# A recommendation model on one core: the second row fetcher takes seven columns, the dense layers come first, and the last tile is worked in units of 32 samples

## The edit

- ScalarE's queue fetches seven columns (tiles 2, 4, 6, 8, 10, 12, 14) instead of five, 64 rows a tile (32, 12, 12 and 8) instead of 44; none is issued ahead of the first tile.
- The two dense layers run for all 2048 samples at the start, in four steps of 512, before the first tile's work on ScalarE and TensorE; before, they ran batch by batch.
- The last two tiles are one batch instead of two.
- The last tile comes in four units of 32 samples: each gathered column holds four fields, one for each quarter of the partitions. Each unit has its own transposes, copies and round of products.
- The last batch's top layer runs in two parts: 160 columns (tile 14 and the first unit) after the first unit, and 96 after the last.

```diff
-BATCHES = [(0, 4), (4, 8), (8, 12), (12, 14), (14, 15), (15, 16)]
+BATCHES = [(0, 4), (4, 8), (8, 12), (12, 14), (14, 16)]
+DENSE = BATCH // BANK
-ACT_TILES = (3, 6, 9, 12, 14)
+ACT_TILES = (2, 4, 6, 8, 10, 12, 14)
-FIRST_ROWS, AFTER_FIRST_CHUNK, AFTER_CHUNKS, BETWEEN_ROUNDS = 24, 26, 10, 8
+AFTER_FIRST_CHUNK, AFTER_CHUNKS, AFTER_ROUND = 32, 12, (12, 8)
@@ GpSimd, last tile
-            for c, (f0, f1) in enumerate(LAST_CHUNKS):
-                if c == 1:
+            for n in range(UNITS):
+                if n == 2:
                     pool.wait_ge(chunk_transposed[1], LAST)
-                for f in range(f0, f1):
-                    gather(LAST, f, last_gathered[c])
+                for col in UNIT_COLS[n]:
+                    gather(LAST, col, unit_gathered[n])
@@ ScalarE
-            fetch_some(FIRST_ROWS)
+            dense_batch(0)
+            for k in range(DENSE):
+                hidden_relu(k)
+                if k + 1 < DENSE:
+                    dense_batch(k + 1)
+                dense_out_relu(k)
+
             for t in range(LAST):
                 n = batch_of[t]
-                first = t == BATCHES[n][0]
+                first = t == BATCHES[n][0] and n > 0
                 odd_fields(0, t)
+                dense_slots(t)
                 if first:
-                    dense_batch(n)
-                dense_slots(t)
-                if first and n > 0:
                     top_relu(n - 1)
                 fetch_some(AFTER_FIRST_CHUNK)
                 odd_fields(1, t)
-                if first and n > 0:
+                if first:
                     store_scores(n - 1)
                 fetch_some(AFTER_CHUNKS)
-                gram_round(0, t)
-                if first:
-                    hidden_relu(n)
-                fetch_some(BETWEEN_ROUNDS)
-                gram_round(1, t)
-                if first:
-                    dense_out_relu(n)
+                for r in range(ROUNDS if t < LAST - 1 else FINE_ROUNDS):
+                    gram_round(r, t)
+                    if r < ROUNDS:
+                        fetch_some(AFTER_ROUND[r])
...
+            t = LAST
+            odd_unit(0)
             dense_slots(t)
+            gram_round(0, t)
+            part_relu(0)
+            odd_unit(1)
+            gram_round(1, t)
+            store_part(0)
+            odd_unit(2)
+            gram_round(2, t)
+            odd_unit(3)
+            gram_round(3, t)
+            part_relu(1)
+            store_part(1)
@@ TensorE
+            for k in range(DENSE):
+                hidden_layer(k)
+                dense_out_layer(k)
+
             for t in range(LAST):
                 n = batch_of[t]
-                first = t == BATCHES[n][0]
+                first = t == BATCHES[n][0] and n > 0
                 transpose_chunk(t, 0)
-                if first and n > 0:
+                if first:
                     top_layer(n - 1)
                 transpose_chunk(t, 1)
-                if first and n > 0:
+                if first:
                     score(n - 1)
-                gram_round(t, 0)
-                if first:
-                    hidden_layer(n)
-                gram_round(t, 1)
-                if first:
-                    dense_out_layer(n)
+                if t < LAST - 1:
+                    gram_round(t, 0)
+                    gram_round(t, 1)
+                else:
+                    for r in range(FINE_ROUNDS):
+                        fine_round(t, r)
...
+            transpose_unit(0)
+            fine_round(LAST, 0)
+            for m in range(2):
+                top_part(m, 0)
+            transpose_unit(1)
+            fine_round(LAST, 1)
+            score_part(0)
+            for n in range(2, UNITS):
+                transpose_unit(n)
+                fine_round(LAST, n)
+            for m in range(2):
+                top_part(m, 1)
+            score_part(1)
```

More of the change, by code:

```diff
@@ L15 @@
 HALF = P // 2
-UNITS = 2
-UNIT = HALF // UNITS
+UNITS = 4
+UNIT = P // UNITS
+SIDE = UNIT // 2
+COLS = FIELDS // UNITS
+SHARED = UNITS * COLS
 GROUPS = HALF // GROUP
@@ L26 @@
 LAST = TILES - 1
-LAST_CHUNKS = [(0, 8), (8, 16), (16, 24), (24, 26)]
-LAST_ROUNDS = 4
-LAST_RG = GROUPS // LAST_ROUNDS
-BATCHES = [(0, 4), (4, 8), (8, 12), (12, 14), (14, 15), (15, 16)]
+PAIR = 2 * COLS + 1
+UNIT_COLS = [[PAIR * (n // 2) + (COLS + 1) * (n % 2) + g for g in range(COLS + 1 - n % 2)] for n in range(UNITS)]
+LATE = 3 * UNIT
+EARLY = 2 * P - LATE
+FINE_ROUNDS = UNITS
+FINE_RG = GROUPS // FINE_ROUNDS
+BATCHES = [(0, 4), (4, 8), (8, 12), (12, 14), (14, 16)]
+DENSE = BATCH // BANK
 WIDE = 4
@@ L88, in rec_kernel @@
         price_bc = sb("price_bc", [P, BATCH])
[L89 to L91 removed]
+        dense = sb("dense", [D, BANK])
+        hidden = sb("hidden", [BM1, BANK])
+        dense_out = sb("dense_out", [BM2, BATCH])
         top = [sb(f"top{m}", [P, WIDE * P]) for m in range(2)]
@@ L121, in rec_kernel @@
         chunk_gathered = [sem(f"chunk_gathered{c}") for c in range(NC)]
-        last_gathered = [sem(f"last_gathered{c}") for c in range(len(LAST_CHUNKS))]
+        unit_gathered = [sem(f"unit_gathered{n}") for n in range(UNITS)]
         chunk_transposed = [sem(f"chunk_transposed{c}") for c in range(NC)]
-        last_transposed = sem("last_transposed")
+        unit_transposed = sem("unit_transposed")
         trans_evac_dve = sem("trans_evac_dve")
@@ L136, in rec_kernel @@
         top_summed = [sem(f"top_summed{m}") for m in range(2)]
-        top_made = sem("top_made")
+        top_made = [sem(f"top_made{m}") for m in range(2)]
         score_summed = sem("score_summed")
@@ L197, in evacuate_chunk, with evacuate_unit, evacuate_shared, last_part @@
             return last
[L199 to L211, removed]
-            return last
+        def evacuate_unit(copy, n, kk):
+            src = ps_trans[D * kk:D * (kk + 1), BANK * (n % 2):BANK * (n % 2) + COLS // 2 * P]
+            src = src.rearrange("p (m q h b) -> p h m q b", m=COLS // 2, q=UNITS, h=2)
+            for h in range(2):
+                dst = feats[D * h:D * (h + 1), SIDE * n:SIDE * (n + 1), 1:1 + SHARED]
+                dst = dst.rearrange("p b (m k q) -> p k m q b", m=COLS // 2, k=2, q=UNITS)
+                last = copy(dst[:, kk], src[:, h])
+            return last
+        def evacuate_shared(copy, n):
+            at = BANK * (n % 2) + COLS // 2 * P
+            src = ps_trans[0:D, at:at + P].rearrange("p (w e h b) -> p h w e b", w=2, e=2, h=2)
+            for h in range(2):
+                dst = feats[D * h:D * (h + 1), SIDE * n:SIDE * (n + 2), SLOTS - 2:SLOTS]
+                last = copy(dst.rearrange("p (w b) e -> p w e b", w=2), src[:, h])
+            return last
+        last_batch = batch_of[LAST]
+        def last_part(m, late):
+            if not late:
+                return slice(0, EARLY), ps_mlp[m][:, 0:EARLY]
+            return slice(EARLY, 2 * P), ps_trans[:, BANK * m:BANK * m + LATE]
         block = ctx.enter_context(nc.Block())
@@ L227, in _ @@
                     fetch_rows(sp, "sp_row", t, SP_FIELD, n * P, p0, REGS, sp_fetched[n])
-            sp.wait_ge(score_stored, len(BATCHES))
-            sp.dma_start(out.rearrange("(o b) -> o b", o=1), scores[:, :]).then_inc(out_written, 16)
-            sp.wait_ge(out_written, 16)
+            for late in range(2):
+                part = slice(BATCH - LATE, BATCH) if late else slice(0, BATCH - LATE)
+                sp.wait_ge(score_stored, len(BATCHES) + late)
+                sp.dma_start(out.rearrange("(o b) -> o b", o=1)[:, part], scores[:, part]).then_inc(out_written, 16)
+            sp.wait_ge(out_written, 16 * 2)
         @block.gpsimd
@@ L339, in top_relu, with part_relu @@
                 nc.scalar.activation(top[0][:, 0:width(n)], ps_mlp[0][:, 0:width(n)], ACT.Relu, bias=const(BT1))\
-                    .then_inc(top_made, 1)
+                    .then_inc(top_made[0], 1)
+            def part_relu(late):
+                part, sums = last_part(0, late)
+                act.wait_ge(top_summed[0], last_batch + 1 + late)
+                nc.scalar.activation(top[0][:, part], sums, ACT.Relu, bias=const(BT1)).then_inc(top_made[0], 1)
             def store_scores(n):
@@ L450, in top_relu, with part_relu @@
                 nc.vector.tensor_scalar(top[1][:, 0:width(n)], ps_mlp[1][:, 0:width(n)], const(BT1 + 1), 0.0,
-                                        ALU.add, ALU.max).then_inc(top_made, 1)
+                                        ALU.add, ALU.max).then_inc(top_made[1], 1)
+            def part_relu(late):
+                part, sums = last_part(1, late)
+                dve.wait_ge(top_summed[1], last_batch + 1 + late)
+                nc.vector.tensor_scalar(top[1][:, part], sums, const(BT1 + 1), 0.0, ALU.add, ALU.max)\
+                    .then_inc(top_made[1], 1)
             for t in range(LAST):
@@ L458, in _ @@
                 even_fields(1, t)
-                for r in range(ROUNDS):
```

(86 more changed lines are left out.)

152 lines of the change are left out of this document (71 added, 81 removed).

## What the kernel has to compute

```python
emb = emb_tables[jnp.arange(NUM_FIELDS)[:, None], x_cat]      # (26, 2048, 64)
emb = jnp.transpose(emb, (1, 0, 2))
dense_embed = price[:, None] @ Wp + bp
feats = jnp.concatenate([emb, dense_embed[:, None, :]], axis=1)
gram = jnp.einsum('bid,bjd->bij', feats, feats)
interactions = gram[:, _IU, _JU]                               # 351 pairs
h = jax.nn.relu(dense_embed @ W1 + b1)                         # 128
dense_out = jax.nn.relu(h @ W2 + b2)                           # 64
concat = jnp.concatenate([interactions, dense_out], axis=1)
t = jax.nn.relu(concat @ Wt1 + bt1)                            # 256
out = (t @ Wt2 + bt2)[:, 0]
```

## Baseline

| what | before |
| --- | --- |
| time, median of 3 | 525.71 us |
| time of the profiled execution | 526.71 us |
| its span in the profile | 524.6 us |
| GpSimd busy | 382.8 us (73%) |
| ScalarE busy, without the issue of DMAs | 166.8 us (32%) |
| VectorE busy | 149.2 us (28%) |
| TensorE matmul busy | 250.0 us (48%) |
| TensorE mean granted clock | 0.704 |
| rows issued by SyncE's queue / ScalarE's queue | 1152 / 640 |

### Profiler output for the unedited kernel

One profiled execution on the slowest core, in us unless ns is written; L12 is line 12 of the kernel. 1 busy time (PEld: TensorE's weight loads), 2 busy tenths in 40 slices (PEclk: granted clock), 3 DMA queues, 4 the chain that ended last, 5 costly groups with the idle time before them and its releaser, 6 DMA issues.

```text
span 524.6 us, 8045 instructions
## 1 busy us (share of the span) xinstructions
PE 250.0 (48%) x1496; PEld 180.9 (34%) x1496; DVE 149.2 (28%) x370; ACT 166.8 (32%) x405; POOL 382.8 (73%) x411
## 2 busy tenths in 40 slices
PE   0006325151469544344068862515145964466785
PEld 0005124051344233333053351515134443354664
DVE  6103304033140332314033124233314033242463
ACT  0023404133160251505024034232305125162663
POOL 6777777777777777777777777777777777777750
PEclk9999655565568775757555977565657886588699
DMA  6333333333323333333333333333333333332210
GB/s 190 28 28 28 29 29 27 29 28 28 28 29 27 29 28 29 28 28 29 27 30 26 29 28 28 28 30 27 28 29 28 27 30 27 29 29 27 27 23 2
DMA packets 17526, 16.50 MB, mean 31 GB/s; under 512 B 10530, under 2 KB 10786, under 8 KB 17347
## 3 DMA queue, kind: packets, MB, share of 16 engines
q0 software_dynamic: 12864, 13.20, 31.0%
q1 hardware_dynamic: 2884, 2.49, 1.5%
q10 hardware_dynamic: 1728, 0.30, 0.3%
HBM read 15.95 MB, written 0.01 MB: 30 GB/s over the span
## 4 chain that ended last, share of the span: by engine, by line
POOL 48%; issue 21%; PE 15%; ACTq 7%; ACT 5%; DMA 3%; DVE 1%; POOLq 0%
POOL gathered L251 46%; PE ps_mlp L571 6%; ACTq L171 6%; ACT gram L186 4%; PE ps_gram L540 4%; DMA gathered<-in_table,row_idx 2%; PE ps_trans L500 2%; POOL pairs_of L251 1%; PE ps_mlp L563 1%; ACTq L168 1%; PE ps_trans L484 1%; DMA pairs_of<-in_table,row_idx 1%; DVE gram L186 1%; PE ps_mlp L579 0%; ACT feats L196 0%
## 5 line engine op out<-in xcount | busy, mean ns | idle before, releaser
L251 POOL DMA_INDIRECT gathered<-in_table,row_idx x390 | 370.3, 949 | 120.5 <-issue 117.5
L540 PE MATMUL ps_gram<-feats 64*128 64x128 f32 x1024 | 110.5, 398 | 88.4 <-ACT gram L186 56.0
L540 PEld LDWEIGHTS ps_gram<-feats 64*128 64x128 f32 x1024 | 102.7, 301 | 104.3 <-issue 89.5
L186 DVE COPY gram<-ps_gram 32x112 f32<-32x112 f32 (+1 forms) x272 | 94.3, 347 | 154.8 <-PE ps_gram L540 151.5
L186 ACT COPY gram<-ps_gram 32x112 f32<-32x112 f32 (+1 forms) x272 | 94.8, 349 | 126.9 <-PE ps_gram L540 86.2
L500 PE MATMUL ps_trans<-ident,gathered 128*128 128x128 f32 x195 | 40.6, 364 | 175.1 <-DMA pairs_of<-in_table,row_idx 96.0
L500 PEld LDWEIGHTS ps_trans<-ident,gathered 128*128 128x128 f32 x195 | 30.6, 188 | 186.5 <-issue 186.2
L196 ACT COPY feats<-ps_trans 64x448 f32<-64x448 f32 (+1 forms) x60 | 34.2, 570 | 167.9 <-PE ps_trans L500 110.4
L196 DVE COPY feats<-ps_trans 64x448 f32<-64x448 f32 (+1 forms) x60 | 36.6, 610 | 147.3 <-PE ps_trans L500 146.5
L571 PE MATMUL ps_mlp<-gram,wt1p_sb 128*128 128x512 f32 (+2 forms) x168 | 60.6, 521 | 4.0 <-ACT gram L186 2.9
L571 PEld LDWEIGHTS ps_mlp<-gram,wt1p_sb 128*128 128x128 f32 x168 | 31.8, 223 | 34.5 <-issue 29.0
(11 more groups left out here) (31 smaller groups left out, 52.8 us busy)
## 6 DMA issues: line engine op xcount, KB each, us to landing
pairs_of<-in_table SPq DMA_DIRECT2D x1152, 0.2 KB
pairs_of<-in_table ACTq DMA_DIRECT2D x640, 0.2 KB
gathered<-in_table,row_idx POOLq DMA_INDIRECT x390, 3.4
price_bc<-in_price SPq DMA_DIRECT2D x1, 1024.0 KB, 6.3
wt1p_sb<-in_wt_pairs SPq DMA_DIRECT2D x1, 896.0 KB, 8.4
raw_idx<-in_x_cat SPq DMA_DIRECT2D x1, 195.0 KB, 2.8
pairs_of<-in_table,row_idx POOLq DMA_INDIRECT x12, 3.3
w_sb<-in_w ACTq DMA_DIRECT2D x2, 32.0 KB, 3.4
```

Source lines behind the costliest of these rows:

```text
L186: last = copy(gram_to[QUAD * c:QUAD * (c + 1), n % 2, t - BATCHES[n][0], :, rg * r:rg * (r + 1), :, s], source[QUAD * s:QUAD * (s + 1), :, ...
L251: pool.indirect_dma_start(out=field_at(t, f, 1), out_offset=None, in_=rows, in_offset=bass.IndirectOffsetOnAxis(ap=row_idx[:, at:at + 1], ...
L540: last = nc.tensor.matmul(ps_gram[:, out_at:out_at + P], group, group, start=True, stop=True)
```

## Expected

GpSimd's gathers were taken to set the time: fewer gathers and a shorter tail gave 521 us, and 9 us of GpSimd waits from ScalarE's lag made 530 us, range 519.5 to 542; slower 0.58.

## On the chip

New time over old: 1.0266, so slower.

The changed kernel takes 539.89 us (median of ten runs, 536.09 to 542.21); the kernel before took 525.92 us beside it (524.5 to 526.21). The ratio is 1.0266, with a 95% interval of 1.0242 to 1.029: slower by 14 us. The mean granted clock of TensorE went from 0.704 to 0.693.

The account below looks back on a forecast made before the run.

Parts of the forecast that it names:

- 9 us of waits of GpSimd: Gather loop, mostly tiles 8 and 12: ScalarE's lag outgrows the single gather buffer, transposes come late, GpSimd waits 9 us.
- The tail gets 1.9 us shorter: Behind the last gather: one gram round fewer evicted saves 2.2 us, narrower top layer 0.3; transposes and wider eviction cost 0.6.
- The narrower last top layer saves 0.3 us: Behind the last gather: the last top layer has fewer columns and so takes 0.3 us less.
- Two gathers fewer are 2.5 us: GpSimd's gather stream: 400 gathers instead of 402, one every 1.25 us with nothing holding them up, 2.5 us less.
- a delay of ScalarE by 5 us: Start of the kernel: the dense layers delay ScalarE's first eviction by some 5 us.
- ScalarE's cycle is 30.9 us against 31.1 us of gathers: Each tile: 21.5 us plus 6.8 for twenty more rows, 1.9 for the second gram round, 0.7 waiting for TensorE.
- 7 to 8 us more in tiles 4, 8 and 12: Tiles with the wide top layer: ScalarE also stands waiting for that layer, 7 to 8 us each.
- The other side: ScalarE's cycle is 30 us, it recovers between wide tiles, GpSimd never waits: 521 us; chance of faster 0.35.
- neither branch: The forecast's two outcomes: 530 us with GpSimd waiting 9 us, or 521 us with a shorter ScalarE cycle and no waits.

## Looking back

### Why the prediction was wrong

The prediction had the direction right, 530 us in place of 540, and its range of 519.5 to 542 us held the time, but by luck: the whole loss was to come from 9 us of waits of GpSimd that never came. The forecast loss of 4 us was less than a third of the measured 14 us, and it was put into the wrong part of the kernel.

The main cause is the rewritten last tile, with all that belongs to it: four units, finer product rounds in tile 14 too, one batch instead of two, the top layer in two parts, and other fillers. With the old last tile put back under the rest of the change the kernel took 526.8 us, 12 to 13 of the 14 us less; with ScalarE's old five columns put back under the new last tile it still took 538.75 us.

- *The tail gets 1.9 us shorter, since only one gram round is evicted behind the last gather and the last top layer is narrower.* This is the step that failed. The single eviction came as said (2.18 us instead of 4.47), but the sum took for granted that the fourth unit starts when its columns have landed. It started 9.7 us later, since the three units ahead of it were not done: the tail became 10.6 us longer. Each unit is a chain over three engines (transposes, eviction, products, eviction), and what had been two passes over such a chain became four, with the top layer's first part and the fillers between them.
- What the excess is made of, the runs tell in part. The two groups of eight filler matmuls ahead of the third and fourth unit take 3.7 us each, and TensorE wasn't waiting for columns there: without them the kernel took 535.4 us, 4.5 us less. The last top layer ran at the low clock, 0.50 from 525 us on, after TensorE had stood idle between short groups; the change had dropped the filler that the kernel before has in the wait ahead of this layer. Five fillers in that wait brought the clock to 0.89 and the kernel to 536.1 us, 3.8 us less. Each of the two differences is about as large as its noise (intervals of the ratio to the kernel before 1.0109 to 1.0253 and 1.0128 to 1.0258, against 1.0242 to 1.029 for the changed kernel); the timelines show both, as 2.8 and 3.5 us between the second unit's transposes and the last scores. Both edits together took 534.9 us and gave 4.3 us of that length, so they don't add up: with the early fillers gone, the five late ones ran at the low clock themselves. The first part of the top layer (from 500.67 to 506.85 us) stood ahead of the second unit, whose columns had been there for 12 us. With the second unit put ahead of it, on top of both edits, the kernel took 532.2 us, 2.7 us less, barely clear of the noise; but counted from the first unit's eviction the third unit's transposes came no sooner in the profile, once the clock is allowed for, and only some 1.5 us behind them can be laid to the order. The remaining 6 us over the kernel before (4.5 us by the ratio, 1.0085) were not taken apart by a run; that four units pay the eviction latencies four times is argued from the timeline, not shown.
- *The narrower last top layer saves 0.3 us.* It lost 3 us: from its first half to the last scores it took 8.1 us, before the change 5.05 us (517.43 to 522.48 us). 96 columns at the low level (3.27 us a half) are slower than 128 at the high one (1.80 us). The 2.4 GHz level that the kernel before had there was taken for granted.
- *Two gathers fewer are 2.5 us.* Right in itself; but the dense layers in front kept TensorE from the first transposes, and GpSimd stood for 2.35 us at 38 us. The prediction had seen the dense layers as a delay of ScalarE by 5 us; they ended at 38.9 us, and its first eviction came 13 us later than before.
- *ScalarE's cycle is 30.9 us against 31.1 us of gathers, and 7 to 8 us more in tiles 4, 8 and 12; its lag grows until GpSimd waits 9 us.* This step failed too: behind the first tile GpSimd never waited for more than its pause of 0.3 us. The cycle is shorter, 29.4 to 30.5 us in tiles without the wide layer (from 101.07 to 160.24 us two of them, 29.6 us each). The sum had 0.7 us of waiting for TensorE ahead of the second gram round and 0.34 us a row; in the tile from 101.07 us that round's copies begin 0.04 us behind the row before them (125.78 us), and 32 rows take 10.59 us, 0.33 us each. For 64 rows that makes 1.2 us together. A tile with the wide layer takes 34.8 us (160.24 to 195.00 us), some 5 more, not 7 to 8. ScalarE's timeline in the changed kernel, where `ACTq` is the issue of 32 rows and the `L212` lines are the first evictions of tiles 2, 4 and 5:

```profile
101.07 1.26 ACT L212 COPY feats<-ps_trans 64x448 f32<-64x448 f32 x2 [2.04 <-issue]
...
103.37 10.59 ACTq L178 DMA_DIRECT2D pairs_of<-in_table  x32
...
160.24 1.27 ACT L212 COPY feats<-ps_trans 64x448 f32<-64x448 f32 x2 [1.71 <-issue]
...
195.00 1.26 ACT L212 COPY feats<-ps_trans 64x448 f32<-64x448 f32 x2 [1.61 <-issue]
```

The lag does exist: in the profiled execution tile 14's first chunk is transposed at 469.66 us instead of 465.51. But it was still within what the buffer allows, and most of it was made up again by the first eviction of the last tile (493.94 against 492.57 us). The queue's 31% of the chain of waits is no measure of its price: with that queue relieved of 256 of its 896 rows the time was 538.75 us.

- *The other side: a shorter cycle, and 521 us.* The shorter cycle came, the 521 us did not, since the tail and the wait at the start were in neither branch.

### What to carry to other kernels

When the last stage is cut into finer units so that less is left behind the last transfer, write down for each unit when its data lands and when the unit ahead of it is done; if the second is later, the stage has become a chain of latencies, and what stands between the units (here 7.4 us of fillers, of which 2.8 to 4.5 us came back without them) can add to it. Fillers belong where the engine waits in any case and its clock is still high, and a rewrite should carry over those that were there; ahead of work that is ready they cost time, and once the clock is low they cost more (here 4.13 us instead of 2.43) and give back less. Before two profiles of such a chain are compared, set the same part of it side by side with its granted clock: here the same part of the top layer took 6.2 or 8.7 us by the clock alone. A queue that fills the chain of waits is not thereby the cause: take the load off it and time that.

### What the runs showed of the hardware

- TensorE's clock fell to the low one of its two levels (1.2 and 2.4 GHz) in the midst of the last tile's work: the granted clock from 515 to 525 us was 0.97 with the fillers ahead of the units and 0.50 without them, though the units' own work was the same. The Trainium skill, page "TensorE: Matmul & The Clock Gate", Part 1, says that the throttled state is the default and that activity releases it; these two runs agree. What it cost here is read from rows: 3.27 us for half of a 96-column top layer at the low level, 1.70 us at the high one.
- One 256-byte row costs ScalarE's queue 0.33 to 0.34 us (32 rows in 10.5 to 11.0 us). The Trainium skill, page "Perfetto Trace Analysis", section "What "DMA-bound" means", says that an issuing engine's track that is solid with DMA slices shows the generation of descriptors, not the movement of data; the trace agrees, for all that this queue moved, the 896 rows among it, took 0.4% of the DMA engines' time.
- In the first 38 us the 512-column matmuls of the dense layers, each listed as two passes, took 1.97 to 2.07 us, where the profile lists a granted clock of 1.00. In the kernel before, at the same width, the first layer took 1.91 us at a clock of 0.50 (178.93 us), where it took 2.04 to 2.07 us here, and the second took 1.07 us at 0.98 to 1.00 (188.06 and 314.59 us), where it took 1.97 us here. So the durations at the start are those of the low level, whatever clock is listed; why 1.00 is listed there isn't shown.
- The changed kernel's time is less steady: 536.1 to 542.2 us over ten runs, against 524.5 to 526.2 us for the kernel before beside it. The last tile alone is not the reason, as with the old one put back the ten runs went from 523.8 to 531.0 us; the kernel before went from 524.4 to 528.5 us beside those. The first part of the top layer, 5.9 to 8.7 us by its clock, would give a spread of that size in the new last tile; that it does was not shown.
